# ViT layer with a Switch FFN on one core: both score products of a head pair in two halves of the TensorE array, and the router's product folded into other products

## The diff under test

The keys are kept without masks (`kms` loses its axis of two), and each head of a pair is multiplied in its own 64 rows of the array, into its own PSUM bank. A group is now one pair of heads with 788 scores per partition in two banks: 6 groups of exponentials and 6 of maxima per image in place of 12 and 12, and the next group's matmuls wait until the group before is read. The key copy is made by VectorE alone. The router's product is linear in the sum of attention output and residual, so its columns are appended to the output projection (8 of `W_out` times the router's weights, made once) and to the queries' and keys' projection (8 columns, scaled back by the standard deviation); the parts are added on VectorE in `near` and `lga`, and `turned` and `logits` are gone from TensorE. The loop body holds four steps in place of two, and the orders of all engines are changed.

```diff
-NW = 3 * D
 NF = D + EXPERTS
+W_SW, W_V = 2 * D, 2 * D + EXPERTS
+NW = 3 * D + EXPERTS
...
-        kms = sb("kms", [P, 2, 6, 2, 256], F16)
+        kms = sb("kms", [P, 2, 6, 256], F16)
...
-            with eng.Fori(0, (IMAGES - 8) // 2) as i:
-                step(2 * i + 7, 1, i + 3)
-                step(2 * i + 8, 0, i + 4)
+                step(s, s % 2, s // 2, s % 4)
+            with eng.Fori(0, (IMAGES - 8) // 4) as i:
+                step(4 * i + 7, 1, 2 * i + 3, 3)
+                step(4 * i + 8, 0, 2 * i + 4, 0)
+                step(4 * i + 9, 1, 2 * i + 4, 1)
+                step(4 * i + 10, 0, 2 * i + 5, 2)
...
+                        pool.tensor_tensor(std1[:, p, :], mve[:, 0, :], rstd1[:, :], ALU.mult).then_inc(S["ln1_std"], 1)
...
-                def turned():
-                    if on_d:
-                        act.wait_ge(S["t3_ps"], d + 1)
-                        wait(act, S["lg_ps"], d)
-                        act.activation(t3[:, :, 0:TOK], full7[:, :, 0:TOK], ACT.Copy).then_inc(S["t3_cp"], 1)
...
                 def exps(u):
                     if on_c:
-                        g, kt = u // 2, u % 2
-                        act.wait_ge(S["st_ps"], 12 * c + u + 1)
-                        wait(act, S["ctx_ps"], 3 * (c - 1) + g // 2 + 1)
-                        act.activation(pt[:, kt, 2 * g:2 * g + 2, :].rearrange("p c n -> p (c n)"), ps[:, 2 + u % 2, 0:2 * TOK],
-                                       ACT.Exp, scale=HD ** -0.5).then_inc(S["exp"], 1)
+                        act.wait_ge(S["st_ps"], 6 * c + u + 1)
+                        wait(act, S["ctx_ps"], 3 * (c - 1) + u // 2 + 1)
+                        act.activation(pt[:, :, 2 * u:2 * u + 2, :].rearrange("p k c n -> p c k n"),
+                                       ps[:, 2:4, 0:2 * TOK].rearrange("p c (k n) -> p c k n", k=2), ACT.Exp, scale=HD ** -0.5).then_inc(S["exp"], 1)
...
-                def keys(u):
-                    if on_m:
-                        act.wait_ge(S["k_ps"], 2 * m + u + 1)
-                        wait(act, S["st_ps"], 12 * (m - 1))
-                        act.activation(kms[0:64, p, 3 * u:3 * u + 3, 0, 0:TOK], half6[0:64, 0:3, 0:TOK], ACT.Copy).then_inc(S["k_cpa"], 1)
...
+            pe.wait_ge(S["wf_in"], 16 * 4)
+            for i, n in enumerate((P, 65)):
+                pe.transpose(ps[:, 2, i * P:i * P + n], wf32[0:n, i, 0:P], ident[0:n, 0:n])
+                pe.transpose(ps[0:64, 3, i * P:i * P + n], wf32[0:n, i, P:D], ident[0:n, 0:n]).then_inc(S["wo_turn"], 1)
+            pe.wait_ge(S["wot"], 2)
+            pe.wait_ge(S["wcent"], 4)
+            for i, n in enumerate((P, 65)):
+                o = ps[0:n, 2, 256 + i * EXPERTS:256 + (i + 1) * EXPERTS]
+                pe.matmul(o, wot[:, 0, i * P:i * P + n], wstage[:, 0, W_SW:W_V], start=True, stop=False)
+                pe.matmul(o, wot[0:64, 1, i * P:i * P + n], wstage[0:64, 1, W_SW:W_V], start=False, stop=True).then_inc(S["wo_sw"], 1)
...
                 def scores_t(u):
                     if on_c:
-                        g, kt = u // 2, u % 2
-                        pe.wait_ge(S["q2_cp"], 2 * c + (1 if g < 3 else 2))
-                        wait(pe, S["exp"], 12 * c + u - 1)
-                        for i in range(2):
-                            last = pe.matmul(ps[:, 2 + u % 2, i * TOK:(i + 1) * TOK], kms[:, 1 - p, g, i, kt * P:(kt + 1) * P],
-                                             q2t[:, g, 0:TOK], start=True, stop=True)
+                        pe.wait_ge(S["q2_cp"], 2 * c + (1 if u < 3 else 2))
+                        wait(pe, S["exp"], 6 * c + u)
+                        for kt in range(2):
+                            for i in range(2):
+                                r = slice(64 * i, 64 * i + 64)
+                                last = pe.matmul(ps[:, 2 + i, kt * TOK:(kt + 1) * TOK], kms[r, 1 - p, u, kt * P:(kt + 1) * P], q2t[r, u, 0:TOK],
+                                                 start=True, stop=True)
...
-                            o = ps[:, 5, t * D:(t + 1) * D]
-                            pe.matmul(o, t2[:, 0, t * P:(t + 1) * P], wf32[:, 0, 0:D], start=True, stop=False)
-                            last = pe.matmul(o, t2[0:65, 1, t * P:(t + 1) * P], wf32[0:65, 1, 0:D], start=False, stop=True)
+                            o = ps[:, 5, t * NF:(t + 1) * NF]
+                            pe.matmul(o, t2[:, 0, t * P:(t + 1) * P], wf32[:, 0, :], start=True, stop=False)
+                            last = pe.matmul(o, t2[0:65, 1, t * P:(t + 1) * P], wf32[0:65, 1, :], start=False, stop=True)
...
                 def maxima(u):
                     if on_m:
-                        q, g = u // 6, u % 6
                         pe.wait_ge(S["q_cp"], 2 * m + (1 if u < 3 else 2))
-                        wait(pe, S["s_max"], 12 * m + u - 1)
-                        pe.matmul(ps[:, u % 2, 0:2 * TOK], qt[:, g, q * P:(q + 1) * P], kms[:, p, g, :, 0:TOK], start=True, stop=True).then_inc(S["s_ps"], 1)
+                        wait(pe, S["s_max"], 6 * m + u)
+                        for q in range(2):
+                            for i in range(2):
+                                r = slice(64 * i, 64 * i + 64)
+                                last = pe.matmul(ps[:, i, q * TOK:(q + 1) * TOK], qt[r, u, q * P:(q + 1) * P], kms[r, p, u, 0:TOK], start=True, stop=True)
+                        last.then_inc(S["s_ps"], 1)
...
-                        stacked(ps[:, 4, 0:2 * D], 1 - p, t, 0, 2 * D).then_inc(S["qk_ps"], 1)
+                        stacked(ps[:, 4, 0:W_V], 1 - p, t, 0, W_V).then_inc(S["qk_ps"], 1)
...
-                def turned():
+                def prefix():
+
                     if on_d:
-                        pe.wait_ge(S["h2"], d + 1)
-                        pe.wait_ge(S["q2_cp"], 2 * upto(d + 2))
-                        pe.wait_ge(S["t2_cp"], d + 1)
-                        turn_full(rec[:, p, :, :], D).then_inc(S["t3_ps"], 1)
-
-                def logits():
-                    if on_d:
-                        pe.wait_ge(S["t3_cp"], d + 1)
                         pe.wait_ge(S["rope_b"], 2 * upto(d + 4))
                         pe.wait_ge(S["v_cp"], upto(d + 3))
-                        wait(pe, S["route"], 12 * d - 3)
-                        for t in range(2):
-                            o = ps[:, 4, t * EXPERTS:(t + 1) * EXPERTS]
-                            pe.matmul(o, t3[:, 0, t * P:(t + 1) * P], wf32[:, 0, D:NF], start=True, stop=False)
-                            last = pe.matmul(o, t3[0:64, 1, t * P:(t + 1) * P], wf32[0:64, 1, D:NF], start=False, stop=True)
-                        last.then_inc(S["lg_ps"], 1)
...
                 queries2(0)
-                values()
                 keys(0)
                 scores_t(0)
+                values()
+                keys(1)
                 queries2(1)
                 scores_t(1)
+                queries(0)
                 project(0)
                 scores_t(2)
-                keys(1)
+                weighted(0)
+                queries(1)
+                maxima(0)
                 scores_t(3)
-                turned()
+                project(1)
+                arrive()
                 scores_t(4)
+                weighted(1)
+                maxima(1)
+                embed(0)
                 scores_t(5)
-                weighted(0)
-                queries(0)
-                scores_t(6)
-                project(1)
-                queries(1)
-                scores_t(7)
-                maxima(0)
-                maxima(1)
-                scores_t(8)
-                arrive()
-                scores_t(9)
                 maxima(2)
-                weighted(1)
+                embed(1)
+                weighted(2)
                 maxima(3)
-                scores_t(10)
-                scores_t(11)
+                embed(2)
+                context(0)
                 maxima(4)
-                embed(0)
+                embed(3)
+                context(1)
+                squares()
                 maxima(5)
-                weighted(2)
-                maxima(6)
-                logits()
-                maxima(7)
-                context(0)
-                embed(1)
-                maxima(8)
-                maxima(9)
-                context(1)
-                embed(2)
-                maxima(10)
+                prefix()
                 context_turned()
-                maxima(11)
-                embed(3)
-                squares()
-                prefix()
                 context_out()
...
                 def largest(u):
                     if on_m:
-                        q, g = u // 6, u % 6
                         if u == 0:
                             wait(dve, S["m_lo"], m)
-                        dve.wait_ge(S["s_ps"], 12 * m + u + 1)
-                        dve.tensor_reduce(mx[:, q, 2 * g:2 * g + 2], ps[:, u % 2, 0:2 * TOK].rearrange("p (b n) -> p b n", b=2), AX.X, ALU.max).then_inc(S["s_max"], 1)
```

(158 more changed lines are left out.)

30 lines of the change are left out of this document (11 added, 19 removed).

## The program it belongs to

```python
q = q * cos + rotate_every_two(q) * sin
k = k * cos + rotate_every_two(k) * sin
scores = einsum('bhqd,bhkd->bhqk', q, k) / sqrt(hd)
probs = softmax(scores, axis=-1)
ctx = einsum('bhqk,bhkd->bhqd', probs, v)
h = h + (ctx @ W_out + b_out)
# FFN
xf = layernorm(h)
probs = softmax(xf @ switch_w + switch_b, axis=-1)
prob_max, routes = max(probs), argmax(probs)
# tokens sorted by prob_max per expert; the first `capacity` go through the expert:
h = h + where(keep, expert(xf), xf) * prob_max
```

## Where the time went without the edit

| what | value |
|---|---|
| median of 3 runs | 2028.63 us (2023.91 to 2030.76) |
| time of the profiled execution | 2034.42 us |
| span in the profile | 2032.6 us |
| TensorE matmul (PE) busy | 1788.2 us, 88% |
| TensorE weight load (PEld) busy | 1462.2 us, 72% |
| VectorE (DVE) busy | 1610.4 us, 79% |
| ScalarE (ACT) busy | 1284.5 us, 63% |
| GpSimd (POOL) busy | 1332.5 us, 66% |
| chain that ended last | PE 83%, issue 6%, DVE 5% |

### Profiler output for the unedited kernel

How to read it: one execution, slowest core, us unless ns; L and a number is a source line. 1 busy time by engine, 2 the same in 40 slices (tenths; PEclk the granted TensorE clock), 3 DMA queues, 4 the chain that set the end, 5 groups by cost and what they waited for, 6 DMA issues and landing times.

```text
span 2032.6 us, 67165 instructions
## 1 busy us (share of the span) xinstructions
PE 1788.2 (88%) x19494; PEld 1462.2 (72%) x19495; DVE 1610.4 (79%) x4636; ACT 1284.5 (63%) x2724; POOL 1332.5 (66%) x2244
## 2 busy tenths in 40 slices
PE   2479999999999999999999999998711399999998
PEld 2458787878787777778787878776411299988997
DVE  4578999999999999999999999997338666665664
ACT  0157777676767676777777676765222277766765
POOL 4356767676767677676767676763258467776775
PEclk9779999999999999999999999998555599999999
DMA  6022222231222222222222121210044111111110
GB/s 139 22 55 55 66 50 70 48 72 48 69 50 65 55 61 59 57 63 54 65 50 69 48 72 48 69 35 25 10 136 126 48 49 55 56 51 50 52 54 25
DMA packets 129558, 119.51 MB, mean 59 GB/s; under 512 B 11180, under 2 KB 123087, under 8 KB 129365
## 3 DMA queue, kind: packets, MB, share of 16 engines
q1 hardware_dynamic: 117102, 97.36, 20.2%
q0 software_dynamic: 12384, 21.21, 3.0%
HBM read 87.40 MB, written 35.59 MB: 61 GB/s over the span
## 4 chain that ended last, share of the span: by engine, by line
PE 83%; issue 6%; DVE 5%; DMA 2%; POOL 1%; ACT 1%; SPq 1%; POOLq 0%; DVEq 0%; ACTq 0%
PE ps L626 13%; PE ps L1401 9%; PE ps L1417 8%; PE ps L602 8%; PE ps L668 7%; PE ps L734 7%; PE ps L653 7%; PE ps L609 6%; PE ps L693 2%; PE ps L694 2%; PE ps L678 2%; PE ps L775 2%; PE ps L755 2%; PE ps L774 1%; DMA gb<-in_gr_dram 1%
## 5 line engine op out<-in xcount | busy, mean ns | idle before, releaser
L971 DVE TENSOR_REDUCE mx<-ps 128x2 f32<-128x394 f32 x768 | 410.4, 554 | 28.2 <-PE ps L734 27.9
L484 ACT ACTIVATE pt<-ps 128x394 f32<-128x394 f32 x768 | 356.1, 494 | 75.0 <-PE ps L653 69.0
L626 PE MATMUL ps<-wfs,xs 121*128 121x193 f16 x3072 | 307.3, 251 | 14.1 <-DVE xs L925 12.2
L385 POOL TENSOR_TENSOR qks<-qk,qks 128x192 f16<-128x192 f32 x256 | 154.3, 623 | 225.8 <-ACT qks L510 225.8
L626 PEld LDWEIGHTS ps<-wfs,xs 121*128 121x128 f16 x3072 | 271.9, 99 | 25.5 <-issue 14.6
L653 PE MATMUL ps<-q2t,kms 128*128 128x197 f16 x1536 | 247.5, 249 | 9.0 <-ACT pt L484 2.2
L734 PE MATMUL ps<-kms,qt 128*128 128x394 f16 x768 | 237.8, 337 | 4.9 <-DVE mx L971 4.8
L1526 DVE TENSOR_TENSOR hl<-hf,hh 128x512 f16<-128x512 f32 x171 | 119.0, 696 | 154.3 <-ACT hh L1323 154.3
L1401 PE MATMUL ps<-xt,w1s 128*128 128x256 f16 x1710 | 200.6, 276 | 1.8 <-issue 1.8
L602 PE MATMUL ps<-wst,t 128*128 128x384 f16 (+1 forms) x1280 | 190.9, 288 | 5.0 <-DVE rb L977 4.9
L1294 POOL DMA_INDIRECT out_dram<-orow,xr x114 | 146.7, 1287 | 65.1 <-issue 51.6
(11 more groups left out here) (245 smaller groups left out, 4554.5 us busy)
## 6 DMA issues: line engine op xcount, KB each, us to landing
xb<-in_xt_dram SPq DMA_DIRECT2D x64, 741.1 KB
xr<-records SPq DMA_DIRECT2D x57, 196.0 KB, 2.5
hp<-hx SPq DMA_DIRECT2D x64, 96.0 KB
hr<-hp SPq DMA_DIRECT2D x64, 96.0 KB
f<-in_L_ffn_w_dram SPq DMA_DIRECT2D x8, 576.0 KB
wr<-in_wr_dram SPq DMA_DIRECT2D x1, 3630.0 KB
hp<-hx SPq DMA_DIRECT2D x64, 51.0 KB
hr<-hp SPq DMA_DIRECT2D x64, 51.0 KB
```

The source lines that it names most:

```text
L385: pool.tensor_tensor(qks[:, 1 - p, t, HEADS * w:HEADS * (w + 1), 1 + w, :], src[:, w, :, :], hi[:, w, :, :], ALU.subtract).then_inc(S["qk_ ...
L484: act.activation(pt[:, kt, 2 * g:2 * g + 2, :].rearrange("p c n -> p (c n)"), ps[:, 2 + u % 2, 0:2 * TOK], ACT.Exp, scale=HD ** -0.5).then ...
L626: last = pe.matmul(ps[:, 6, t * 256:t * 256 + D + 1], xs[:, a, k, t * P:(t + 1) * P], wfs[:, w, k, :], start=(k == 0 and j == 0), stop=(k ...
L971: dve.tensor_reduce(mx[:, q, 2 * g:2 * g + 2], ps[:, u % 2, 0:2 * TOK].rearrange("p (b n) -> p b n", b=2), AX.X, ALU.max).then_inc(S["s_ma ...
```

## Expected

TensorE bounds each 20.55 us step; it falls to about 17.0, VectorE takes over at 18.3, plus 1.1 waiting gives 19.4. Over 64 steps 74 us less, minus a few for setup: 1,957 us, range 1,915 to 2,010.

## On the chip

The edit cost 6.2% of the run time.

The kernel after takes 2154.79 us (median; 2153.67 to 2155.28) against 2029.7 us for the kernel before: the ratio is 1.0619, 95% interval 1.0594 to 1.0644. It is slower by 125 us where 72 us less was forecast.

The account below looks back on a forecast made before the run.

Parts of the forecast that it names:

- VectorE at 18.3 us a step: Images' stage: VectorE takes over as bound; 18.9 us less 1.2 for the maxima plus 0.6 for `near` and `lga`.
- The halving of the score matmuls: TensorE, images' stage: score matmuls' 4.1 us a step halves if both row halves work at once, 2.0 us less.
- 1.1 us a step for the hand-over: Images' stage: allowance for engines waiting for one another with groups no longer double-buffered, giving 19.4 us a step.
- counter-case of a slower kernel: Halves do not overlap (TensorE 19.0 us), twelve groups cost 0.2 us bubbles: 21.4 us a step, about 2,083 us; slower: 0.10.
- The router's eight matmul instructions and four transposes: TensorE, images' stage: eight fp32 matmul instructions go (1.3 us a step), and four fp32 transposes (up to 0.4).

## Afterwards

### Why the prediction was wrong

**The main cause of the measured outcome.** The kernel became 125 us slower through two things outside the products that were changed, and both are shown by undoing them: that gives back 180 us. The first is the loop body of four steps. With two steps in the changed kernel, and a small copy to carry the router's part, it took 2050.28 us in place of 2154.79 (ratio 1.0061 in place of 1.0619). With four steps in the unchanged kernel it took 2109.61 us (ratio 1.037). With the longer body instruction packets move in every pass: 87 of 16 KB on one queue in 800 us (1.43 MB) where the kernel before moved none, TensorE and VectorE idle 2.3 and 2.5 us at the jump back, then a mean granted clock of 0.82 over the next 27 us. The second is GpSimd's order, which puts a sum of 1.84 us under the two VectorE instructions that compute the router's logits: they took 1.87 us in place of 0.35. With that order changed as well, the kernel with the two-step body fell from 2050.28 to 1974.4 us, 3.1% below before (2.6 to 3.7%). So the rest of the change gains nearly what was forecast, 3.5%, and the other two turned it into a loss. How the rest comes to its gain is another matter; it is not by the terms of the forecast, as shown below.

**The missing term.** The sum went through what each engine has to do in a step and had no term for the loop body of four steps, so it put it at nothing, and gave no reason. No row of the kernel before could show what a longer body costs; what could be seen was that with two steps none of its 43 and 29 instruction packets falls between 300 and 1,340 us. This term measures 103 us in the images' stage as the kernel was (1429.1 us between the first and last residual addition, 1325.9 with the two-step body), 65 us in the unchanged kernel and 69 us with GpSimd's order put right (1319.8 against 1250.6 us). The halts at the jump are 2.2 to 2.5 us on average: 2.2 on TensorE and 2.4 on VectorE in the kernel after, 2.3 on TensorE and 2.5 on ScalarE in the unchanged kernel with the longer body. The packets of q8 are of 16 KB (1.43 MB in 87 in the kernel after); those of q14 are half as large (0.37 MB in 45).

**VectorE at 18.3 us a step.** The forecast took VectorE's 18.9 us of before, took off 1.2 for fewer and longer maxima and added 0.6 for new small instructions. This term was too small by 1.4 to 1.7 us: an undisturbed step of the kernel after has VectorE busy 19.7 to 20.0 us. A maximum over 788 scores took 0.97 us, not 0.9 (0.4 us a step). Most of the rest is the logits. Their pair was left at 2 x 0.22 us, as measured with one input in PSUM, but in the folded form the inputs lie in SBUF, and while GpSimd's long sum ran the pair took 1.87 us. A maximum, which reads PSUM, kept its time under the same sum: with the good order one ran beside it and took 0.98 us, where the mean of all is 0.97. That GpSimd's sum is what held the logits up is shown by the reordering, 971 to 213 ns for the same instructions; what then ran beside GpSimd's second sum, another instruction with both inputs in SBUF, rose from 175 to 793 ns, so even the good order loses 0.8 us a step there.

**The halving of the score matmuls.** The forecast let the score matmuls' 4.1 us a step halve if the two row halves work at once. They do work at once (four matmuls of 64 rows 0.18 us apart below, where the same scores took 0.34), but not for nothing. In the kernel after, one group of maxima stands right before a group of key-major scores, and that before a projection with all 128 rows (TensorE in order of time):

```profile
710.48 0.34 PE L732 MATMUL ps<-kms,qt 64*128 64x197 f16 x4
710.66 0.33 PE L652 MATMUL ps<-q2t,kms 64*128 64x197 f16 x4
710.93 1.00 PE L600 MATMUL ps<-wst,t 128*128 128x392 f16 x5
```

From one start to the next, four matmuls of 197 columns take 0.18 us when the next group also uses halves, which is half of the 0.34 us of before (there a matmul of 394 columns lasted 333 ns and added 0.17 us on TensorE's path), and 0.27 us when the next uses another shape of the array. Ten of the twelve groups are followed by such a change, so the groups themselves gain about 12 x 0.34 - (2 x 0.18 + 10 x 0.27) = 1.0 us a step, not 2.0. The change into halves costs as much again, and the group ahead of it pays. The same twelve matmuls of `embed` take 1.12 us from start to start before halves (the first two lines) and 1.02 before a group on 128 rows (the last two), as in the kernel before (1.01 us):

```profile
714.14 1.18 PE L624 MATMUL ps<-wfs,xs 121*128 121x193 f16 x12
715.26 0.34 PE L652 MATMUL ps<-q2t,kms 64*128 64x197 f16 x4
...
719.25 1.18 PE L624 MATMUL ps<-wfs,xs 121*128 121x193 f16 x12
720.27 0.49 PE L677 MATMUL ps<-cst,ctxt 128*128 128x128 f32 x3
```

All in all TensorE's busy time fell from 20.3 to 18.5 us a step, not to 17.0. The router's matmuls and transposes had filled 1.5 us of a step of before (706.35 to 707.51 and 717.82 to 718.16 us), so the halves, net of all changes of shape and of the eight added columns, gave about 0.3 us by this estimate. The eight columns are a small part of that: two matmuls of the output projection take 0.34 to 0.35 us from start to start with 200 columns and 0.33 with 192. None of this decided the outcome, since VectorE bounds the step (19.7 us busy of 21.1, TensorE 18.5).

**1.1 us a step for the hand-over.** The forecast allowed this for engines that wait for one another, now that no group is double-buffered. The idea was right that it is small: VectorE's wait for scores was 46.3 us in 208 times in the kernel after but 0.8 us in 242 with two steps in the loop body and GpSimd's order put right. Most of those waits were thus a consequence of the two other causes. The forecast's counter-case of a slower kernel (halves that do not overlap, and a bubble of 0.2 us at each of twelve groups) did not come about; the kernel was slower for other reasons.

**What stood.** TensorE was the bound (99% busy) and VectorE took over, though narrowly: with both other causes undone VectorE is busy 97% and TensorE 94% of the time. The router's eight matmul instructions and four transposes went. With both causes undone the step was 19.72 us against 19.4 forecast, and the time 1974.4 against 1957 us. That this is so close is in part luck: VectorE was busy 19.0 us of the step where 18.3 were forecast, and the waits were 0.7 us where 1.1 were allowed. Not separated: how much of the pass is the halt at the jump, how much the lower clock behind it, and how much the engines' meetings in another phase. The order of GpSimd alone took 7.5 us off a pass, of which 4 x 1.34 = 5.4 us is what it takes off any four steps, so about 2 us of the 7.8 us that the pass was too long came from the bad order behind the jump.

### What to carry to other kernels

Price a longer loop body as a cost of its own: look at the instruction queues of the profile inside the loop, and if they carry nothing with the short body, then a longer body can bring a halt at every jump: here 2.2 to 2.5 us on TensorE and on VectorE or ScalarE, and as much again or more behind it (4.6 and 7.8 us a pass in all). When a value moves from PSUM to SBUF, look at which long GpSimd instruction runs beside its readers on VectorE (here 0.35 us became 1.87); what comes right behind the GpSimd result that they wait for is a bad place for one, and after moving it, look at which reader it meets next. Count what a change of the array's shape costs on both sides of a short group (here 0.09 us behind it and 0.1 ahead of it). Take the steps of a loop one by one before trusting the average of a stretch: 21.1, 21.1, 23.9 and 26.1 us told what 23.1 did not.

### What the runs showed of the hardware that was not expected

- Four matmuls on 64 rows, 197 columns each and alternating between the halves, take 0.18 us from start to start ahead of a group of the same kind and 0.27 us ahead of one on 128 rows; a group of twelve on 128 rows takes 1.12 us ahead of halves and 1.02 us ahead of its like.
- Two VectorE instructions of 8 numbers per partition took 1.87 us beside a GpSimd instruction of 1.84 us and 0.35 us away from it. A maximum that reads PSUM took 0.98 us beside the same GpSimd instruction and 0.97 us on average.
- A halt of 2.29 us on TensorE was followed by a granted clock of 0.58 over the next 1.8 us, and one of 2.58 us, 12 us later, by 5 us at 0.50. The twelve transposes behind the first took 1.14 us in place of 0.72.
- The stall at the jump hit ScalarE too (2.5 us) in the unchanged kernel with the longer body; in the changed kernel, where ScalarE has 6 in place of 12 exponentials a step and no key copies, the longest such wait is 0.2 us.
